# New instruction orders on five engines, and fewer idle products on TensorE

## The diff under test

All engines get a new order of the same steps, the bank table is made anew for it, and the waits of TensorE name other last readers. GpSimd's list still begins with the two `mark_rows`. Of the 20 idle products behind the warm-up, 16 are taken out: the 7 ahead of the first `x1_flip`, the 2 ahead of an `a1_flip` of chunk 2, the 3 ahead of each of the last two `averages1`, and one of the 5 ahead of `qk(1, 0)`. On the queue that stores the result, the first half of chunk 3 is now stored ahead of chunk 2. The core of the diff:

```diff
             exchange_in(3)
             store(0)
             store(1)
+            store_group(3, 0)
             store(2)
-            store_group(3, 0)
             store_group(3, 1)
 
...
             mark_rows(0)
             mark_rows(1)
             x_low(2)
+            x_low(3)
             sub0(0)
-            x_low(3)
+            biased_x(0)
+            low_half("wf")
             probs0(0)
             sub0(1)
-            low_half("wf")
-            biased_x(0)
-            probs0(1)
             biased_x(1)
             biased_x(2)
+            low_half("w1")
+            ones_beside_heads()
+            biased_x(3)
+            probs0(1)
+            low_half("hw")
             y_inverse_std(0)
             sub0(2)
-            low_half("w1")
-            ones_beside_heads()
+            probs0(2)
+            y_inverse_std(1)
             sub0(3)
-            y_inverse_std(1)
-            probs0(2)
             probs0(3)
-            biased_x(3)
-            low_half("hw")
             y_inverse_std(2)
...
             high_half("wv")
             x_high(1)
+            x_high(2)
             q_out(0, 0)
-            x_high(2)
             q_out(0, 1)
+            q_out(0, 2)
             k_out(0, 0)
             k_out(0, 1)
-            q_out(0, 2)
+            q_out(1, 0)
             k_out(0, 2)
-            q_out(1, 0)
             k_out(1, 0)
             x_high(3)
             q_out(1, 1)
             high_half("wf")
+            k_out(1, 1)
+            q_out(1, 2)
+            k_out(1, 2)
             exp0(0)
-            high_half("w1")
-            q_out(1, 2)
-            k_out(1, 1)
-            k_out(1, 2)
-            probs0_out(0, 0)
-            exp0(1)
-            bias_high()
-            probs0_out(0, 1)
-            ctx_high(0, 0)
-            ctx_high(0, 1)
             q_out(2, 0)
-            k_out(2, 0)
             q_out(2, 1)
             q_out(2, 2)
+            k_out(2, 0)
             k_out(2, 1)
+            probs0_out(0, 0)
+            probs0_out(0, 1)
+            high_half("w1")
+            high_half("hw")
             k_out(2, 2)
-            high_half("hw")
             q_out(3, 0)
+            ctx_high(0, 0)
+            exp0(1)
+            ctx_high(0, 1)
             probs0_out(1, 0)
...
-            term_weights()
             x_low(1)
+            edge_bias(0)
             low_half("wv")
-            edge_bias(0)
-            v_out(0, 0)
+            edge_bias(1)
             scores_out(0, 0)
             scores_out(0, 1)
             max0(0)
+            term_weights()
             sum0(0)
             recip0(0)
-            edge_bias(1)
-            edge_bias(2)
-            v_out(0, 1)
-            v_out(1, 0)
+            v_out(0, 0)
+            missing_edges(0)
+            missing_edges(1)
             scores_out(1, 0)
-            missing_edges(0)
             scores_out(1, 1)
             max0(1)
-            sum0(1)
-            recip0(1)
-            v_out(1, 1)
-            missing_edges(1)
+            v_out(0, 1)
             ctx_low(0, 0)
...
+            elu(2, 0)
             result(1, 0)
             result(1, 1)
             kept_x1(2, 1)
             kept_x1(3, 0)
-            elu(2, 0)
+            gated(2, 0)
             elu(2, 1)
-            gated(2, 0)
+            kept_x1(3, 1)
             gated(2, 1)
             denominators(3, 0)
             denominators(3, 1)
             average(3, 0)
             average(3, 1)
             z_stats(2, 0)
-            kept_x1(3, 1)
             elu(3, 0)
             z_stats(2, 1)
             gated(3, 0)
+            z_moments(2)
             elu(3, 1)
-            z_moments(2)
             plus_x1(3, 0)
             gated(3, 1)
             z_stats(3, 0)
             z_moments_of(0)
             plus_x1(3, 1)
+            result(2, 0)
             z_stats(3, 1)
             z_moments_of(1)
-            result(2, 0)
             result(2, 1)
             result(3, 0)
             result(3, 1)
...
                 if c == 1 and m == 0:
-                    idle(to, 5)
+                    idle(to, 4)
                 pe.wait_ge(s_xl[c], 1)
...
             def x1_flip(c, g, *readers):
                 when_read(*readers)
-                if c == 0 and g == 0:
-                    idle(bank("x1_flip", c, g), 7)
                 pe.wait_ge(s_x1, 2 * c + g + 1)
...
-                if c == 2 and i == 1 and g == 0:
-                    idle(bank("a1_flip", c, 2 * i + g), 2)
                 pe.wait_ge(s_exp1, 2 * c + i + 1)
...
-                if c >= 2:
-                    idle(bank("pv1", c, 0), 3)
...
             qk(1, 0)
-            v_of(0, 0)
+            qk(1, 1)
             scores0(0, (s_q_sb, 2))
-            qk(1, 1, (s_k_sb, 1))
-            qk(1, 2, (s_k_sb, 2))
-            v_of(0, 1, (s_q_sb, 3))
-            v_of(1, 0, (s_k_sb, 3))
-            scores0(1, (s_k_sb, 4), (s_v_sb, 1))
-            v_of(1, 1, (s_s0_sb, 1))
-            s0_flip(0, 0, (s_s0_sb, 2))
-            s0_flip(0, 1, (s_k_sb, 5))
-            qk(2, 0, (s_k_sb, 6))
...
+            qk(1, 2, (s_q_sb, 3))
+            qk(2, 0, (s_k_sb, 1))
+            v_of(0, 0, (s_k_sb, 2))
+            v_of(0, 1, (s_k_sb, 3))
+            scores0(1, (s_k_sb, 4), (s_s0_sb, 1))
+            qk(2, 1, (s_s0_sb, 2))
+            qk(2, 2, (s_k_sb, 5))
+            s0_flip(0, 0, (s_k_sb, 6))
+            s0_flip(0, 1, (s_v_sb, 1))
+            qk(3, 0, (s_s0_sb, 3))
+            context0(0, (s_s0_sb, 4), (s_v_sb, 2))
+            v_of(1, 0, (s_k_sb, 7))
+            scores0(2, (s_k_sb, 8), (s_t0_sb, 1))
+            qk(3, 1, (s_t0_sb, 2))
+            wf_of(0, 0, (s_k_sb, 9))
+            wf_of(0, 1, (s_cl, 1))
+            v_of(1, 1, (s_cl, 2))
+            s0_flip(1, 0, (s_s0_sb, 5))
+            s0_flip(1, 1, (s_y, 1))
+            qk(3, 2, (s_y, 2))
+            context0(1, (s_s0_sb, 6), (s_v_sb, 3))
+            v_of(2, 0, (s_t0_sb, 3))
+            v_of(2, 1, (s_t0_sb, 4))
+            wf_of(1, 0, (s_v_sb, 4))
+            wf_of(1, 1, (s_cl, 3))
+            x1_flip(0, 0, (s_cl, 4))
```

More of the change, by code:

```diff
@@ L50, in graph_attention_pair @@
         "first_k": ((3, 4, 5),),
[8 rows of a table removed]
[L59 to L64, removed]
[8 rows of a table added]
+        "h_flip": ((5, 2), (7, 6), (5, 3), (7, 1)),
+        "terms": ((5,), (2,), (0,), (7,)),
+        "logits": ((3, 2, 4, 7), (5, 3, 4, 7), (6, 5, 3, 4), (6, 5, 3, 4)),
+        "a1_flip": ((1, 2, 4, 7), (0, 1, 6, 5), (2, 0, 7, 6), (3, 4, 6, 1)),
+        "gate": ((4, 7), (3, 7), (1, 5), (7, 5)),
+        "pv1": ((5, 3), (4, 0), (2, 0), (2, 7)),
     }
@@ L606, in _ @@
             high_half("wf")
+            k_out(1, 1)
+            q_out(1, 2)
+            k_out(1, 2)
             exp0(0)
-            high_half("w1")
-            q_out(1, 2)
-            k_out(1, 1)
-            k_out(1, 2)
-            probs0_out(0, 0)
-            exp0(1)
-            bias_high()
-            probs0_out(0, 1)
-            ctx_high(0, 0)
-            ctx_high(0, 1)
             q_out(2, 0)
-            k_out(2, 0)
             q_out(2, 1)
             q_out(2, 2)
+            k_out(2, 0)
             k_out(2, 1)
+            probs0_out(0, 0)
+            probs0_out(0, 1)
+            high_half("w1")
+            high_half("hw")
             k_out(2, 2)
-            high_half("hw")
             q_out(3, 0)
+            ctx_high(0, 0)
+            exp0(1)
+            ctx_high(0, 1)
             probs0_out(1, 0)
             probs0_out(1, 1)
-            k_out(3, 0)
             q_out(3, 1)
-            x1_high(0, 0)
-            k_out(3, 1)
             ctx_high(1, 0)
             ctx_high(1, 1)
+            q_out(3, 2)
+            bias_high()
+            k_out(3, 0)
+            k_out(3, 1)
             exp0(2)
-            q_out(3, 2)
             k_out(3, 2)
+            x1_high(0, 0)
             x1_high(0, 1)
             h_plain(0, 0)
-            exp0(3)
             h_plain(0, 1)
+            probs0_out(2, 0)
+            probs0_out(2, 1)
             tanh(0, 0)
@@ L643, in _ @@
             x1_high(1, 0)
-            probs0_out(2, 0)
-            probs0_out(2, 1)
+            x1_high(1, 1)
+            ctx_high(2, 0)
             terms_high(0)
-            ctx_high(2, 0)
+            exp0(3)
             ctx_high(2, 1)
+            h_plain(1, 0)
+            tanh(1, 0)
+            h_plain(1, 1)
             probs0_out(3, 0)
-            x1_high(1, 1)
-            h_plain(1, 0)
-            h_plain(1, 1)
             probs0_out(3, 1)
@@ L655, in _ @@
             leaky(0, 1)
-            tanh(1, 0)
+            leaky(0, 2)
+            leaky(0, 3)
             tanh(1, 1)
-            x1_high(2, 0)
             ctx_high(3, 0)
             terms_high(1)
-            leaky(0, 2)
             ctx_high(3, 1)
-            leaky(0, 3)
+            x1_high(2, 0)
+            gate_out(0, 0)
             x1_high(2, 1)
+            gate_out(0, 1)
+            leaky(1, 0)
+            leaky(1, 1)
```

(239 more changed lines are left out.)

91 lines of the change are left out of this document (1 added, 90 removed), and 16 rows, old and new, of the table BANK.

## The computation

```python
def gnn0(x):                     # 6 heads of 64
    q, k, v = x @ Wq + bq, x @ Wk + bk, x @ Wv + bv
    probs = softmax(q @ k.T / sqrt(64) + where(adj, 0, -9e15))
    return (probs @ v) @ Wf + bf
def gnn1(x):                     # 12 heads of 32
    h = einsum("bnd,ade->bane", x, W)
    a = leaky(tanh(h) @ w_src + swap(tanh(h) @ w_dst), 0.2)
    a = softmax(where(adj, a, -999))
    f = elu(merge(a @ h + b))
    gate = sigmoid(x @ H_w.T + H_b)
    return gate * f + (1 - gate) * x
x = layernorm(x + gnn0(x))       # x: (128, 64, 384) float32
x = layernorm(x + gnn1(x))
```

## Baseline

| what | value |
|---|---|
| time, median of 3 runs | 143.88 us (143.44 to 144.24) |
| the profiled execution's own time | 145.27 us |
| its span on the slowest core, 5 | 143.5 us |
| span of the other seven cores | 141.2 to 141.8 us |
| TensorE (PE) busy | 122.5 us, 85% |
| VectorE (DVE) busy | 102.9 us, 72% |
| ScalarE (ACT) busy | 75.7 us, 53% |
| GpSimd (POOL) busy | 61.5 us, 43% |
| chain that ended last, by engine | PE 53%, DVE 16%, DMA 12%, issue 7%, ACT 5% |

### Profiler output for the unedited kernel

The page is one execution under the profiler, slowest core; times in us unless marked ns, Lnnn a source line. Parts: engine busy times, 40 slices in busy tenths (PEclk is TensorE's granted clock), DMA queues, the critical chain, the costliest instruction groups (busy, mean ns, idle before and its releaser), DMA issues.

```text
span 143.5 us, 3776 instructions; the slowest of 8 cores (141.2 to 143.5 us)
## 1 busy us (share of the span) xinstructions
PE 122.5 (85%) x1504; PEld 115.4 (80%) x1504; DVE 102.9 (72%) x198; ACT 75.7 (53%) x160; POOL 61.5 (43%) x70
## 2 busy tenths in 40 slices
PE   5999979999999999998999999999799999940000
PEld 5999969999999989997799799998689999840000
DVE  0493533674336987759657998798799999994991
ACT  4546295614550555037433773997865698570500
POOL 8920055719992650269902044252006084105080
PEclk9999999999999999999999999999999999995555
DMA  4998999400000000000000000000001200020005
GB/s 136 278 278 238 334 329 323 189 9 0 5 0 5 2 5 0 5 0 0 10 22 0 5 14 14 5 0 12 20 4 28 112 2 5 0 107 7 0 0 219
DMA packets 4277, 9.75 MB, mean 68 GB/s; under 512 B 1106, under 2 KB 1940, under 8 KB 4260
## 3 DMA queue, kind: packets, MB, share of 16 engines
q1 hardware_dynamic: 4260, 9.51, 21.0%
HBM read 7.74 MB, written 1.77 MB: 66 GB/s over the span
## 4 chain that ended last, share of the span: by engine, by line
PE 53%; DVE 16%; DMA 12%; issue 7%; ACT 5%; SPq 3%; POOL 1%; POOLq 1%; DVEq 0%; ACTq 0%
PE bank L1112 13%; PE bank L1114 12%; PE bank L1113 12%; DMA x<-x_feat 8%; PE bank L1129 6%; DMA out<-z 3%; PE bank L1285 2%; DVE gate_bias L756 2%; PE bank L1191 2%; PE bank L1210 2%; DVE stats L898 2%; PE bank L1262 2%; PE bank L1247 2%; DVE no_edge L851 1%; DVE z L894 1%
## 5 line engine op out<-in xcount | busy, mean ns | idle before, releaser
L402 POOL TENSOR_TENSOR a<-a,max 128x768 f32<-128x768 f32 x8 | 12.4, 1556 | 17.8 <-DVE max L861 17.8
L374 POOL TENSOR_TENSOR s<-s,stat 128x768 f32<-128x768 f32 x4 | 5.9, 1474 | 17.0 <-DVE stat L807 17.0
L493 ACT ACTIVATE qT<-bank,cols 128x256 f32<-128x256 f32 x12 | 5.7, 475 | 10.8 <-PE bank L1114 10.4
L811 DVE TENSOR_REDUCE stat<-s 128x12 f32<-128x768 f32 x4 | 3.8, 953 | 7.6 <-ACT s L502 7.6
L558 ACT ACTIVATE a<-a 128x768 f32<-128x768 f32 x8 | 6.8, 847 | 4.0 <-POOL a L402 4.0
L856 DVE COPY_PREDICATED_SCALAR a<-no_edge,masked_val 128x768 f32 x8 | 8.7, 1089 | 0.0
L1112 PE MATMUL bank<-w_hi,xh 128*128 128x384 f32 x24 | 8.4, 350 | 0.0
L1112 PE MATMUL bank<-wv_hi,xh 128*128 128x384 f32 x24 | 8.4, 349 | 0.0
L1112 PE MATMUL bank<-wf_hi,ch 128*128 128x384 f32 x24 | 8.3, 344 | 0.0
L824 DVE TENSOR_TENSOR x<-bank,x_token 128x384 f32<-128x384 f32 x8 | 4.4, 555 | 5.3 <-PE bank L1114 5.2
L1112 PE MATMUL bank<-xh,wq_hi 128*128 128x256 f32 x27 | 8.2, 303 | 0.0
(11 more groups left out here) (148 smaller groups left out, 439.1 us busy)
## 6 DMA issues: line engine op xcount, KB each, us to landing
a<-first SPq DMA_DIRECT2D x3, 512.0 KB, 5.1
x_token<-x_tok SPq DMA_DIRECT2D x4, 384.0 KB, 16.5
x<-x_feat SPq DMA_DIRECT2D x3, 384.0 KB, 11.8
out<-z SPq DMA_DIRECT2D x3, 384.0 KB, 2.7
p1T<-wv SPq DMA_DIRECT2D x1, 576.0 KB, 8.7
h_and_values<-wf SPq DMA_DIRECT2D x1, 576.0 KB, 13.1
h_and_values<-w SPq DMA_DIRECT2D x1, 576.0 KB, 14.1
z<-hw_t SPq DMA_DIRECT2D x1, 576.0 KB, 17.1
```

The costliest lines, as they stand in the source:

```text
L374: pool.tensor_tensor(s0_blocks(c), s0_blocks(c), over_nodes(stat0[c % 2][:, 0, :], G * 2 * J0), ALU.subtract).then_inc(s_sub0, 1)
L402: pool.tensor_tensor(a1_blocks(c, part), a1_blocks(c, part), over_nodes(max1_blocks(c, part), OWN // 2), ALU.subtract).then_inc(s_sub1, 1)
L493: act.activation(qT[c % 2][:, m, :], q_first(m) if c == 0 else bank("qk", c, m)[:, 0:C], ACT.Identity, bias=bq_col[:, m:m + 1]).then_inc(s ...
```

## Measured

Faster: a run takes 3.1% less time than it did.

The kernel took 139.68 us (median of 4 runs, 139.38 to 139.69) against 144.06 us for the kernel before beside it (143.44 to 144.59): a ratio of 0.9693, 95% interval 0.965 to 0.9735. In the profiled executions the spans of the eight cores were 141.2 to 143.5 us before and 136.2 to 137.8 us after.

The account below looks back on a forecast made before the run. TensorE was taken to bound the kernel up to about 107 us, then VectorE. Terms -1.9 - 0.45 + 0.45 + 0.3 gave -1.6 us, less 0.6 for unseen waits: -1.0 us, 142.9 us, range 140.9 to 144.9.

Parts of the forecast that it names:

- Half of the idle products' 3.7 us, 1.9 us, reaches the backlog.: TensorE after the start: half the time of the 16 idle products reaches the moment VectorE's backlog sets in, -1.9 us.
- Each product stood in a wait: TensorE's 16 idle products: each stood in a wait, so time is won only where real products fill it.
- From there VectorE is the limit.: From about 107 us to the end VectorE is the limit, busy 9.93 of 10 us from 110 to 120 us.
- At the start little is won or lost.: First scores start near 20.5 us instead of 19.89, with two qk steps ahead instead of a qk and a v step.
- a kept_x1 step moved into the wait for the store: End of the kernel: one 0.5 us step moves into VectorE's 1.98 us wait for chunk 1's store, -0.45 us.
- the result step ahead of the last statistics: End of the kernel: one result step goes first, so GpSimd's last power starts 0.45 us later, +0.45 us.
- the later store of chunk 2: End of the kernel: this largest store left waits for chunk 3's first result, exposing about 0.3 us more.
- The 0.6 us taken off for unseen waits: Whole kernel: allowance for waits of the new order that could not be seen, cutting the gain from 1.6 to 1.0 us.

## Afterwards

### Why the prediction was too high

The forecast was 142.9 us (140.9 to 144.9) and the measured time is 139.68 us against 144.06. The direction was right, but of 4.4 us that came off only 1.0 was forecast.

Two steps of the prediction failed. It gave TensorE's stage 1.9 us, half of the time of the idle products, where 2.9 us came off; and it gave the length of VectorE's late stretch no term at all, where 2.0 us came off. (The stretch runs from the first logits product to the end of VectorE's last reciprocals.) All stretches here are those of core 0, where the span fell by 4.6 us.

**The main cause.** The new order did away with waits, and these were worth more than the idle products that stood in some of them. On TensorE's side the idle products and gaps ahead of the first logits fell from 5.0 to 2.3 us. The largest wait was one that the trace hides. A VectorE step that reads two operands from SBUF (the predicated copy apart), or a tensor_scalar in SBUF, stood until GpSimd was done when it began while GpSimd was at work, and counted as busy all that time. So a missing_edges step took 1.59 us instead of 0.28 and the bias step 2.99 us instead of 0.60, the normalised step behind them came late, and TensorE's second flip of x1 lost 1.8 us (about 1.57 us filled with 7 idle products, 0.20 us of open wait). Two runs show what that wait is worth. With the old orders kept, the normalised step put ahead of the held ones and the 7 idle products out, the kernel took 142.54 us against 145.09 us (ratio 0.9835), and the median span fell by 1.8 us. With the 7 idle products put back into the new kernel, the way to the first logits grew by 1.57 us and the time was 141.40 us against 140.31 (the intervals of these two overlap, the 1.57 us do not depend on them): no wait is left there.

The change itself won these 1.8 us in the other way. It did not bring the inputs of the flips earlier: in the new kernel the first normalised step is held (1.62 us), the bias step too (1.82 us, now behind both normalised steps), and the second normalised step ends 3.0 us later than before. It put four steps of real products ahead of the flips and one between them, so that TensorE finds their inputs ready. Another wait of TensorE, 0.5 us behind a held step at 65 us, is gone; the step is not held there any more. In VectorE's late stretch the held time fell from 3.13 to 1.55 us and VectorE's idle time from 4.11 to 2.70 us, while its work grew by 1.0 us. For the second wait and for the late stretch only the traces of before and after speak.

**"Half of the idle products' 3.7 us, 1.9 us, reaches the backlog."** This is the term that was mis-sized. The stage ahead of the first logits product became 2.9 us shorter, and at about the time for which the term was forecast, VectorE's first result step started at 105.7 us instead of 109.4 us (medians of the cores). The condition was right, that a wait is won only where the new order fills it with real products, and at the flips of x1 it did. The basis was wrong: it took the idle products for the thing that is saved. Taken out of the old orders alone, they saved nothing (145.96 us against 145.09, with a wait of 1.77 us in the place of the 7). What counts is the wait that they pad, together with its uncovered part. Each product stood in a wait, the prediction said; the largest group, of 7, stood ahead of a flip whose input had been ready for 4 us, and padded the wait of the flip behind it.

**"From there VectorE is the limit."** Right, but read as if the length of the backlog were fixed. This term was missing from the sum: the stretch from the first logits to the last reciprocals became 2.0 us shorter (52.56 to 50.54 us), though three more instructions lay in it. A busy share of 9.93 of 10 us does not say that the engine works all this time: a gated step was busy for 1.83 us, of which 1.28 were a hold by GpSimd. With one VectorE step of the new kernel moved to where GpSimd subtracts, that step took 1.58 us instead of 0.55 and the stretch became 1.5 us longer; with a mask step put ahead of a held result step of the old orders, so that the result step no longer starts while GpSimd subtracts, the stretch became 0.55 us shorter, half of the 1.16 us of held time that went. How much of the 2.0 us is holds and how much the new order of dependencies stays open.

**"At the start little is won or lost."** Right, for a reason that was in part not seen. The first scores of core 0 came at 20.08 us against 19.95, where 20.5 us was forecast, behind two qk steps instead of a qk and a v step, that is with about 0.5 us more work done. What the prediction didn't see is that the first low half of x had stood behind the term weights, which waited for their load: on core 0 the half began at 15.02 us before and at 13.65 us after. A new wait of the scores for ScalarE, 0.87 us, took most of that back.

**The end.** Three terms were forecast: -0.45 us for a kept_x1 step moved into the wait for the store, +0.45 for the result step ahead of the last statistics, +0.3 for the later store of chunk 2. The first filled no wait, as the 1.98 us wait was one core's in one execution: the step's 0.47 us moved into the stretch before, and a wait of 0.28 us for ScalarE opened in the place that it left. The second cost its 0.45 us, a wait of the last result for GpSimd's power. (With these two waits VectorE's idle time behind the last reciprocals went from 0.19 to 0.81 us; 0.1 us of smaller gaps went.) The third cost about 0.1 us: the span ended 2.93 us after the last result before, and 3.05 us after. Together that is +0.2 us against the forecast +0.3. That the sum came so close is luck, as one term had nothing to stand on and another was three times too large.

**The 0.6 us taken off for unseen waits** were not needed. New waits did come (0.58 and 0.47 us ahead of two flips near 112 us), but behind the first logits product TensorE's gaps and idle products together fell from 4.6 to 2.2 us.

### What to carry to other kernels

Before a VectorE-bound stretch is taken as fixed, compare each instruction's duration with the median of its kind, and lay those that run over beside GpSimd's timeline: a hold counts as busy time and no table of waits shows it. Keep steps that somebody waits for out of GpSimd's long steps, and put there those that don't mind (here tensor_reduce, the predicated copy, steps that read PSUM) or those whose result nobody needs soon. A wait behind such a step can be won by moving the step or by putting real products ahead of the one that waits. Idle products in a wait cost nothing while the wait is there and all of their time once it is gone, so they are judged anew with each order, and taking them out of a wait that remains can cost the clock.

### What the runs showed of the hardware

- Which VectorE steps were held while GpSimd worked (core 0, the kernel before): tensor_scalar on SBUF (normalised, 1.63 instead of 0.41 us; result, 1.63 instead of 0.47), and scalar_tensor_tensor with two SBUF operands (gated, 1.83 instead of 0.55; the bias step, 2.99 instead of about 0.6). Not held: tensor_reduce (0.95 us with or without), copy_predicated (1.09 us), and v_out and, in the new kernel, scores_out, which read PSUM (0.55 us).
- The first to begin went first: a VectorE step that started 0.16 us ahead of GpSimd's ran in its usual time, and GpSimd's subtraction took 1.64 to 1.72 us instead of 1.48.
- A hold does not end with one step. With the normalised step moved ahead, missing_edges(3), behind another held step, was held again by the next GpSimd step, which followed within 0.1 us: two steps of 0.3 us took 4.22 us.
- In the old orders without idle products, TensorE waited 1.77 us at the second flip of x1 on every core, and behind it the granted clock fell from 1.00 (2.4 GHz) to 0.50 (1.2 GHz) for some 3.5 us on two of the eight, which cost them 1.5 us; with the 7 products in it, it stayed at 1.00 on all.
